# Channel-mixing stage: matrix products in 16-bit halves, group norm two batches ahead on GpSimd, query products one batch behind

### What does this kernel compute?

```python
a4 = att.reshape(b, l, H, S)
m = jnp.mean(a4, axis=-1, keepdims=True)
var = jnp.mean((a4 - m) ** 2, axis=-1, keepdims=True)
att = ((a4 - m) * jax.lax.rsqrt(var + EPS)).reshape(b, l, E) * gn_w + gn_b
x = x + att * g @ Wo.T                       # "out"
xn2 = _ln(x, ln2_w, ln2_b)                   # "mean", "std"
sx2 = _token_shift(xn2, state[:, i0])
xk = xn2 + sx2 * ffn_maa_k
xr = xn2 + sx2 * ffn_maa_r
rr = jax.nn.sigmoid(xr @ ffn_Wr.T)           # "gate"
kk = jnp.square(jax.nn.relu(xk @ ffn_Wk.T))  # "key"
x = x + rr * (kk @ ffn_Wv.T)                 # "value"
Q = x @ Wq.T                                 # next layer, "query"
```

### What does the change do?

The weights and the inputs of the five products are held as pairs of 16-bit halves, the weights scaled by 32; each full-precision matmul becomes three 16-bit matmuls (high-high, high-low, low-high), and the drains divide by 32. ScalarE rounds the high halves, VectorE or GpSimd subtracts for the low ones. The weights land in tiles that the first batch uses later, and the fifth lands after the third is split. Group norm runs up to two batches ahead, with its subtraction, scaling and gating on GpSimd and its affine step on ScalarE; GpSimd also squares the keys and makes the low halves of the attention output and of the queries. Queries of b - 1 stand between gate and value of b. The diff is cut to its core.

```diff
+def split_pairs(pairs):
+    return [p for l, r in pairs for p in ((l.hi, r.hi), (l.hi, r.lo), (l.lo, r.hi))]
 def rwkv_outputs(nc, w, k):
...
-        W = {n: ph.sb(n, [P, C, E]) for n in ("Wo0", "ffn_Wk", "ffn_Wr", "ffn_Wv", "Wq1")}
+        big = lambda n, dt=F32: ph.sb(n, [P, C, T], dt)
+        pair = lambda n: Halves(big(n + "h", F16), big(n + "l", F16))
+        W = {n: pair(n) for n in ("Wo0", "ffn_Wk", "ffn_Wr", "ffn_Wv", "Wq1")}
...
+        gate, g, sq, o, dx, kk, rr, oq = (big(n) for n in ("gate", "g", "sq", "o", "dx", "kk", "rr", "oq"))
+        as_, ms, rs, xs, qs = (pair(n) for n in ("as", "ms", "rs", "xs", "qs"))
+        tot = ph.sb("tot", [P, 2, T])
...
+        weights = [("Wo0", kk), ("ffn_Wk", dx), ("ffn_Wr", rr), ("ffn_Wv", oq), ("Wq1", rr)]
         def order():
             yield 0, "gmean", range(C)
             yield 0, "gstd", range(1)
             yield 0, "gspread", range(C)
+            yield 1, "gmean", range(C)
             yield 0, "out", range(C)
+            yield 1, "gstd", range(1)
+            yield 1, "gspread", range(C)
             yield 0, "mean", range(1)
             yield 0, "std", range(1)
-            yield 1, "gmean", range(C)
             for b in range(B):
-                more = b + 1 < B
                 yield b, "key", range(C)
-                if more:
-                    yield b + 1, "gstd", range(1)
-                yield b, "gate", range(C)
-                if more:
-                    yield b + 1, "gspread", range(C)
-                yield b, "value", range(C)
-                if more:
-                    yield b + 1, "out", range(C)
-                yield b, "query", range(0, 1)
-                if more:
-                    yield b + 1, "mean", range(1)
-                yield b, "query", range(1, 2)
-                if more:
-                    yield b + 1, "std", range(1)
-                yield b, "query", range(2, C)
                 if b + 2 < B:
                     yield b + 2, "gmean", range(C)
+                if b + 1 < B:
+                    yield b + 1, "out", range(C)
+                if b + 2 < B:
+                    yield b + 2, "gstd", range(1)
+                yield b, "gate", range(0, 2)
+                if b + 2 < B:
+                    yield b + 2, "gspread", range(C)
+                if b + 1 < B:
+                    yield b + 1, "mean", range(1)
+                yield b, "gate", range(2, C)
+                if b:
+                    yield b - 1, "query", range(0, 2)
+                if b + 1 < B:
+                    yield b + 1, "std", range(1)
+                if b:
+                    yield b - 1, "query", range(2, C)
+                yield b, "value", range(C)
+            yield B - 1, "query", range(0, 2)
+            yield B - 1, "query", range(2, C)
...
+                def load_weight(j):
+                    sp.dma_start(weights[j][1][:], chunked(w[weights[j][0]])).then_inc(wloaded[j], 16)
...
+                sp.wait_ge(wlow, 3)
+                load_weight(4)
...
-                def project(b, weight, src, part):
-                    if b == 0:
-                        pe.wait_ge(wloaded[weight], 16)
+                def project(weight, src, part):
                     for i in part:
-                        group([(W[weight][:, c, i * P:(i + 1) * P], src[:, c, 0:T]) for c in range(C)])
+                        group(split_pairs([(W[weight][:, c, i * P:(i + 1) * P], src[:, c, :]) for c in range(C)]))
...
+                def weight_high(j):
+                    act.wait_ge(wloaded[j], 16)
+                    nc.scalar.activation(W[weights[j][0]].hi[:], weights[j][1][:], ACT.Identity, scale=WSCALE).then_inc(whigh, 1)
                 def head_square(b):
                     act.wait_ge(gcentred, b + 1)
+                    if b >= 2:
+                        act.wait_ge(totalled, 2 * b - 2)
+                    nc.scalar.activation(sq[:], att[b % 2][:], ACT.Square).then_inc(gsquared, 1)
...
+                def affine(b):
+                    act.wait_ge(weighed, b + 1)
+                    for c in range(C):
+                        nc.scalar.activation(att[b % 2][:, c, :], att[b % 2][:, c, :], ACT.Identity, scale=vec["gn_w"][:, c:c + 1],
+                                             bias=vec["gn_b"][:, c:c + 1]).then_inc(offset, 1)
+                def att_high(b):
+                    act.wait_ge(gated, b + 1)
                     if b:
-                        act.wait_ge(product, ends[b - 1, "std"])
-                    nc.scalar.activation(sq[:], att[b % 2][:], ACT.Square).then_inc(gsquared, 1)
+                        act.wait_ge(product, ends[b - 1, "out"])
+                    nc.scalar.activation(as_.hi[:], att[b % 2][:], ACT.Identity).then_inc(ahigh, 1)
+                def mix_high(b):
+                    if b:
+                        act.wait_ge(product, ends[b - 1, "value"])
+                    for c in range(C):
+                        act.wait_ge(mixed, C * b + c + 1)
+                        nc.scalar.activation(ms.hi[:, c, :], kk[:, c, :], ACT.Identity).then_inc(mhigh, 1)
+                def rmix_high(b):
+                    for c in range(C):
+                        act.wait_ge(rmixed, C * b + c + 1)
+                        nc.scalar.activation(rs.hi[:, c, :], dx[:, c, :], ACT.Identity).then_inc(rhigh, 1)
+                def key_high(b):
+                    act.wait_ge(relu2, b + 1)
+                    nc.scalar.activation(ms.hi[:], kk[:], ACT.Identity).then_inc(khigh, 1)
+                def x_high(b):
+                    act.wait_ge(done, b + 1)
+                    nc.scalar.activation(xs.hi[:], x[b % 2][:], ACT.Identity).then_inc(xhigh, 1)
+                act.wait_ge(small, 16 * (len(vec) + 1))
                 for b, what, part in order():
...
                             drain(g[:, c, :], ACT.Identity)
                         if b == 0:
-                            head_square(b)
+                            head_square(0)
+                        elif b == 1:
+                            att_high(0)
+                            weight_high(1)
+                            head_square(1)
                     elif what == "gstd":
                         if b:
                             act.wait_ge(product, ends[b - 1, "gspread"])
                         drain(gstd[:], ACT.Sqrt, bias=k["eps5"][:])
+                        if b == 0:
+                            weight_high(0)
+                        elif b == 1:
+                            weight_high(2)
+                        else:
+                            key_high(b - 2)
                     elif what == "gspread":
                         act.wait_ge(gcentred, b + 1)
                         for c in part:
                             drain(g[:, c, :], ACT.Identity)
+                        if b == 0:
+                            affine(0)
                     elif what == "out":
-                        if b:
-                            act.wait_ge(mixed, 2 * C * b)
                         for c in part:
-                            drain(o[:, c, :], ACT.Identity)
+                            drain(o[:, c, :], ACT.Identity, scale=1.0 / WSCALE)
+                        if 0 < b < B - 1:
+                            head_square(b + 1)
+                        elif b == B - 1:
+                            key_high(b - 1)
...
                     elif what == "std":
                         drain(std[:], ACT.Sqrt, bias=k["eps5"][:])
+                        if b == 0:
+                            weight_high(4)
+                            att_high(1)
+                            mix_high(0)
+                            rmix_high(0)
+                        elif b == 1:
+                            att_high(2)
+                            mix_high(1)
                     elif what == "key":
+                        for c in part:
+                            drain(kk[:, c, :], ACT.Relu, scale=1.0 / WSCALE)
                         if b:
-                            act.wait_ge(product, ends[b - 1, "value"])
-                        for c in part:
-                            drain(kk[:, c, :], ACT.Relu)
-                            if c == 1 and b + 1 < B:
-                                head_square(b + 1)
+                            x_high(b - 1)
+                        if b == B - 1:
+                            key_high(b)
                     elif what == "gate":
-                        if b:
+                        if b == 0:
+                            act.wait_ge(wlow, 5)
+                        else:
                             act.wait_ge(done, b)
                         for c in part:
-                            drain(rr[:, c, :], ACT.Sigmoid)
+                            drain(rr[:, c, :], ACT.Sigmoid, scale=1.0 / WSCALE)
+                        if part.stop == C and b + 2 < B:
+                            affine(b + 2)
                     elif what == "value":
                         if b:
```

(199 more changed lines are left out.)

131 lines of the change are left out of this document (41 added, 90 removed).

### Where does the old version spend its time?

One profiled execution on the slowest core, in us unless ns is written; L12 is line 12 of the kernel. 1 busy time (PEld: TensorE's weight loads), 2 busy tenths in 40 slices (PEclk: granted clock), 3 DMA queues, 4 the chain that ended last, 5 costly groups with the idle time before them and its releaser, 6 DMA issues. The chain is left out here.

```text
span 5502.1 us, 73277 instructions
## 1 busy us (share of the span) xinstructions
PE 5023.4 (91%) x27986; PEld 1788.5 (33%) x27986; DVE 3585.3 (65%) x4570; ACT 2793.7 (51%) x5277; POOL 1944.1 (35%) x900
## 2 busy tenths in 40 slices
PE   6988999998788899997899999996999999987999
PEld 2433333433233233332222222222433333323444
DVE  5659898987453777770799999972567777731110
ACT  2433444443232366663488888882246666661111
POOL 0006565565000477873000000000038888880000
PEclk9998999999899799999999999997999999998999
DMA  2333334333210333313111111112442323202000
GB/s 99 123 113 114 112 94 106 107 96 94 87 61 30 80 74 81 68 43 127 46 33 35 33 31 33 35 22 90 120 101 63 73 62 73 47 22 102 23 23 15
DMA packets 464391, 383.89 MB, mean 70 GB/s; under 512 B 174415, under 2 KB 363700, under 8 KB 463368
## 3 DMA queue, kind: packets, MB, share of 16 engines
q1 hardware_dynamic: 464032, 379.13, 25.7%
HBM read 242.83 MB, written 135.14 MB: 69 GB/s over the span
## 5 line engine op out<-in xcount | busy, mean ns | idle before, releaser
L2721 DVE TENSOR_REDUCE att_part<-att_scores 128x2 f32<-128x802 f32 x1024 | 953.0, 985 | 107.8 <-PE att_scores L2560 95.7
L2694 ACT ACTIVATE att_prob<-att_lower 128x512 f32<-128x512 f32 (+1 forms) x1664 | 883.2, 597 | 126.5 <-PE att_lower L2574 105.3
L3490 DVE TENSOR_REDUCE att_part<-att_scores 128x1 f32<-128x423 f32 x1280 | 675.6, 589 | 241.6 <-PE att_scores L3221 241.4
L1292 POOL TENSOR_TENSOR scan_z<-scan_r,scan_states 128x512 f32<-128x512 f32 x256 | 450.2, 1763 | 776.5 <-DVE scan_states L1368 769.7
L3474 POOL TENSOR_TENSOR att_acc<-att_acc,att_prob 128x1024 f32<-128x1024 f32 (+2 forms) x240 | 671.2, 2797 | 51.7 <-ACT att_prob L3434 22.6
L3434 ACT ACTIVATE att_prob<-att_lower 128x512 f32<-128x512 f32 (+1 forms) x1088 | 563.3, 603 | 243.9 <-PE att_lower L3233 242.1
L2297 DVE TENSOR_REDUCE att_part<-att_scores 128x1 f32<-128x401 f32 x1024 | 515.5, 566 | 162.9 <-PE att_scores L2111 162.7
L2589 PE MATMUL att_lower<-att_prob,att_v 128*32 128x256 f32 (+1 forms) x6144 | 521.8, 412 | 19.7 <-issue 19.7
L2236 ACT ACTIVATE att_prob<-att_scores 128x512 f32<-128x512 f32 (+1 forms) x832 | 431.0, 602 | 196.3 <-PE att_scores L2123 196.2
L2277 POOL TENSOR_TENSOR att_acc<-att_acc,att_prob 128x1024 f32<-128x1024 f32 (+2 forms) x176 | 449.7, 2555 | 69.3 <-ACT att_prob L2236 56.3
L2708 POOL TENSOR_TENSOR att_out<-att_sums_sb,att_spread 128x512 f32<-128x512 f32 x32 | 40.7, 1271 | 1162.4 <-DMA att_spread<-recips 1162.4
(11 more groups left out here) (326 smaller groups left out, 7364.4 us busy)
## 6 DMA issues: line engine op xcount, KB each, us to landing
v<-scan_val SPq DMA_DIRECT2D x96, 256.0 KB, 2.3
att_v<-v SPq DMA_DIRECT2D x32, 768.0 KB
att_spread<-recips SPq DMA_DIRECT2D x64, 256.0 KB
mix_plane<-in_mask SPq DMA_DIRECT2D x16, 800.5 KB, 6.7
att_k<-k1hi SPq DMA_DIRECT2D x32, 400.2 KB
att_k<-k3hi SPq DMA_DIRECT2D x32, 400.2 KB
scan_x<-in_ctx_t SPq DMA_DIRECT2D x12, 1024.0 KB, 6.0
o<-att_out SPq DMA_DIRECT2D x32, 256.0 KB, 2.0
```

Source lines behind the costliest of these rows:

```text
L1292: nc.gpsimd.tensor_tensor(Z[n % ZR][:], src["r"][n // HS % 2][:], S[n % SR][:, 0:T], ALU.mult).then_inc(zdone, 1)
L2694: nc.scalar.activation(prob[g % NP][0:kw(kt), h, :], scores2[0:kw(kt), n % RING2, :], ACT.Exp).then_inc(exped, 1)
L2721: nc.vector.reduce_max(part[q % 2][:, :, ec, piece], scores1[:, bank["unit", p], :, 0:PIECE], AX.X).then_inc(reduced, 1)
L3490: nc.vector.reduce_max(part[q % 2][:, hc, piece:piece + 1], scores1[:, bank["piece", p], 0:PIECE], AX.X).then_inc(reduced, 1)
```

### How fast was the old version?

| | before |
|---|---|
| median of 3 runs | 5504.9 us (5502.63 to 5506.85) |
| span of the profiled execution | 5502.1 us |
| TensorE / VectorE / ScalarE / GpSimd busy, whole span | 91% / 65% / 51% / 35% |
| stretch of the changed stage in the trace | 1375 to 1790 us |
| in that stretch: TensorE, VectorE, ScalarE, GpSimd busy | 332.8, 182.0, 103.8, 0 us |
| TensorE busy in two middle batches (1449 to 1538.8, 1538.8 to 1627.1) | 81.4 of 89.8 us, 80.5 of 88.3 us |
| granted TensorE clock in the stage (share of full speed) | 0.90 |
| granted clock from 1375 to 1449 (first batch's prologue), from 1538.8 to 1627.1 (a middle batch) | 0.71, 0.96 |

### What was predicted before the run?

TensorE was taken to set the pace where the change acts. Products -74, waits -6, prologue +7 and tail +5 gave -68 us; with 8 us given back, 5505 - 60 = 5445 us, range 5418 to 5474.

### Faster or slower?

Change in run time: -0.32%.

| | before | whole change |
|---|---|---|
| median | 5503.8 us (6 runs) | 5486.5 us (6 runs, 5479.9 to 5488.2) |
| ratio to before, 95% interval | | 0.9968 [0.9956, 0.9979] |
| span of the profiled execution | 5502.1 us | 5485.8 us |
| changed stage, first group mean to the next stage's first fill | 414.7 us | 396.5 us |
| TensorE busy / not busy in it | 332.8 / 81.9 us | 265.3 / 131.2 us |

What follows compares the result with a forecast made beforehand.

Steps and rivals of the forecast that it cites:

- the allowance: Changed stage: 8 us given back from the 68 us gain for VectorE and GpSimd slowing each other and a lower clock.
- The count: Per batch: some 41 us on VectorE, 40 on ScalarE, 27 on GpSimd, all fitting under TensorE's 60 us.
- Products: Five products in four batches on TensorE: each 10.3 us instead of 14.0, saving 74 us in all.
- Waits of the three full batches: TensorE's waits between key products: about 8 us a batch become about 6, 6 us gained over three batches.
- Prologue: Before the first key product: about 7 us longer, from added group norm passes, weight splitting and a delayed std drain.
- Tail: End of the stage: about 5 us longer, from splitting x before the last query product and GpSimd's slower last low half.
- Clock: Lower granted TensorE clock after the new stalls; shares the 8 us given back with VectorE and GpSimd slowing each other.
- The rival: Mix, value and high halves wait for each other: 25 us or more lost per batch, 5517 us; slower by over 0.2%: 0.02.

### Why was the prediction wrong?

The forecast was 5445 us (5418 to 5474); the kernel took 5486.5. The direction was right, the gain was 17 us instead of 60.

**Main cause.** The change puts up to six passes of 128x2048 per batch on GpSimd, 20 in all. While one runs, VectorE's two-input passes, its copies and its one-input scalings are held until it ends. VectorE's layer norm and mix stand right ahead of the next key product, so this lengthened the kernel: a centring of 2.29 us took up to 6.21, a copy of 0.17 up to 4.01. Summed on that chain it is 37 us: 12.9 in the first batch's prologue, 24.5 in the three batches after it. With the same passes moved to VectorE, and GpSimd idle, the kernel took 5451.9 us, 0.9912 of before instead of 0.9968, although VectorE had 20 passes more. That lies inside the range forecast for the whole change. With each GpSimd pass cut down to two columns it took 5442.1 us, with fills that only write in the passes' places 5459.4 us (the results of these two kernels are of no use), and with the same work on GpSimd in passes of a quarter's length 5471.4 us. In the whole change and in these three the held time on that chain is 37.4, then 0, 13.1 and 22.5 us: the less VectorE is held, the shorter the kernel.

**The step that failed** is the allowance: "I give back 8 us for VectorE and GpSimd slowing each other and for a lower granted clock". The mutual slowing was named, but got 8 us, shared with the clock, from no row. It is a full stop, paid by whoever comes second, and it is worth 37 us on this path. The count that all three engines "fit under the 60 us that TensorE then needs" (41, 40 and 27 us a batch) compared them one by one, but VectorE and GpSimd take turns, and 37.4 of the 42.6 us for which VectorE was held lie in a chain that TensorE waits for.

The stop could be read from the kernel before, in the first layer's scan stage (timeline of VectorE and GpSimd; lines left out):

```profile
1234.37 2.26 DVE L1424 TENSOR_TENSOR scan_lo<-scan_kf,scan_hi 128x2048 f16<-128x2048 f32 x1
...
1234.53 3.24 POOL L1292 TENSOR_TENSOR scan_z<-scan_r,scan_states 128x512 f32<-128x512 f32 x1 [1.16 <-DVE scan_states L1368]
...
1238.93 1.28 POOL L1292 TENSOR_TENSOR scan_z<-scan_r,scan_states 128x512 f32<-128x512 f32 x1 [1.16 <-DVE scan_states L1368]
```

GpSimd's pass of 1.28 us took 3.24, because VectorE's two-input pass had started 0.16 us ahead of it: it ended 1.14 us after VectorE's.

**The sum.** Forecast for the stage, in us: -74 of products, -6 of waits in the full batches, +7 of prologue, +5 of tail, 8 given back, -60 in all. Measured: -67.5 of TensorE's work, and TensorE's idle time changed by +15.6 in the full batches, +27.7 in the prologue and +6.0 in the tail, -18.2 in all. Less the held time (24.5 and 12.9 us) the two large ones are -8.9 and +14.8: an estimate of the stage without the hold is then 359 us, and with the passes on VectorE it took 361.2.

**Point by point:**

- Products. Forecast: 14.0 us becomes 10.3, 74 us in all. The sum itself was a little off: 48 matmuls of 0.22 us are 10.6 us, and twenty products would save 69 us. TensorE's busy time in the stage fell by 67.5 us (332.8 to 265.3). A product that follows another takes 10.5 us; one that follows a wait takes 11.9 to 13.2 us, since its first matmuls (a dozen in the key product of batch 1) are spaced 0.43 us instead of 0.22.
- Waits of the three full batches. Forecast: from 8 to 6 us each. TensorE was idle 8.1, 7.8 and 10.4 us before (26.3 in all), and 19.4, 15.9 and 6.5 us in the whole change (41.9). With the passes on VectorE it was 13.5, 6.7 and 4.2 us: 24.5 in all, where 18 were forecast. Without the hold this term is 6 us off, by the first of the three.
- Prologue. Forecast: 7 us longer. It is 27 us longer, and still 16 us with the passes on VectorE (90.4 us against 74.0). In that kernel the first product starts 8.0 us later (ScalarE now waits for all small loads before its first drain, and the group norm has an affine step and two roundings more) and takes 2.6 us less; the mean product stands 11.6 us behind it instead of 5.0, since VectorE has the next batch's RECIPROCAL of 3.35 us and a weight's low half of 2.23 us ahead of the residual; the last part, from the variance product to key, is 4.3 us longer. The sum is 16.3, and the windows give 16.4. So this term was too small by 9 us even without the hold. This division is read from the trace and not tested by a run of its own.
- Tail. Forecast: 5 us longer, product savings aside. TensorE's idle time from the last batch's key product to the end rose from 15.8 to 21.8 us, 6 us.
- Clock. The granted clock of the stage is 0.82 against 0.90 before, but low readings lie in stretches with much idle time (0.64 in the prologue, 0.96 in the batch with the least). Seven products after a wait lose 1.4 to 2.7 us each, 14 us in all; before, five lost 1.7 to 3.0 us each, 11 us in all (key took 16.65 and 15.70 us where 14.0 is the undisturbed length). By these products, some 3 us of the missed gain are the clock's, an estimate.
- The rival, "the in-order queues lock into one chain" with 25 us lost per batch, had the right symptom but neither cause nor size: the batches still got shorter.

### What carries over to other kernels?

Before moving passes from VectorE to GpSimd, list what VectorE does in the same microseconds. In these runs a VectorE pass with two inputs in SBUF, a copy or a scaling by constants waited for the whole rest of a GpSimd pass that had started first, and the longer GpSimd pass (4.5 us against 2.3) set the price. Work on GpSimd cost nothing only where VectorE was idle, ran RECIPROCAL, or was off the critical chain; here it was cheaper to give VectorE all of it. In a profile such a wait hides in the duration, so compare each group's mean with the same form undisturbed, not the idle columns, and look for it in the kernel before, if the two engines already meet there.

### What did the runs show of the hardware?

- A copy of 128x4 took 4.01 us because it came 0.53 us behind the start of a GpSimd pass of 4.51 us; its size has nothing to do with its price.
- RECIPROCAL of 128x512 was never stretched (3.35 us in every kernel of this stage), also where it started between GpSimd passes of 128x512 that ran back to back; and a GpSimd pass that started behind it took its usual 4.07 us.
- A fill of 128x2048 on GpSimd takes 1.80 us, in 32 and in 16 bits. It holds back copies and one-input scalings of VectorE (four of 128x512 took 8.06 us instead of 2.30), and leaves two-input passes alone (2.29 us).
- GpSimd's square of a 128x2048 tile with itself took 3.60 us undisturbed, two different tiles 4.50 us, with a 16-bit output 4.07 us.
